# Twelve of 32 sums in high and low part, eight low parts on GpSimd, a seventh pair by DMA, and no loop over blocks

### What is the reference?

```python
h = pe[ids]
h = h + attention(layernorm(h), W, b)        # recurrent, over 256 tokens
x = layernorm(h)
top_p = two largest of softmax(x @ Wg), divided by their sum
out = 0
for i in range(2):
    w_in = x * top_p[..., i:i+1]
    g = gelu(einsum('btd,edf->ebtf', w_in, W1) + b1, exact)
    out = out + einsum('ebtf,efd->btd', g, W2) + b2_sum
h = h + out
```

### What does the change do?

Chunks 3, 7, ..., 31 stay split, and chunks 6, 14, 22 and 30 are split as well. The low parts of the first eight are made on GpSimd, three steps behind its additions, those of the other four on VectorE. Four buffers hold high and low parts instead of two. The pair 24, 25 is summed by DMA, so that GpSimd adds 18 chunks of a block. The blocks are written out one after the other instead of in a loop. Two tiles of the start-up share the memory of the ring of products.

```diff
-DMA_SUMS = (0, 4, 8, 12, 16, 20)
+DMA_SUMS = (0, 4, 8, 12, 16, 20, 24)
...
-SPLIT_CHUNKS = range(3, CHUNKS, 4)
-SPLIT_BUFS = 2
-HI_LAG, LO_LAG = 2, 4
+POOL_LOW = [c for c in range(CHUNKS) if c % 4 == 3]
+DVE_LOW = [c for c in range(CHUNKS) if c % 8 == 6]
+SPLIT_CHUNKS = sorted(POOL_LOW + DVE_LOW)
+SPLIT_BUFS = 4
+HI_LAG, LO_LAG, POOL_LO_LAG = 2, 4, 3
...
-        tab_xn = sb("tab_xn", [tab_p, tab_tiles, D])
-        tab_xnT = sb("tab_xnT", [P, tab_tiles, tab_p])
+        tab_xn = ring_flat[0:tab_p, 0:tab_tiles * D].rearrange("p (j d) -> p j d", j=tab_tiles)
+        tab_xnT = ring_flat[:, tab_tiles * D:tab_tiles * (D + tab_p)].rearrange("p (j r) -> p j r", j=tab_tiles)
...
-            eng, body = body_of
-            body(0, 0)
-            body(1, 1)
-            with eng.Fori(1, blocks // 2 - 1) as j:
-                body(j * 2, 0)
-                body(j * 2 + 1, 1)
-            body(blocks - 2, 0, rows_left=False)
-            body(blocks - 1, 1, rows_left=False, front_left=False)
+            _, body = body_of
+            for b in range(blocks):
+                body(b, b % 2, rows_left=b < blocks - 2, front_left=b < blocks - 1)
...
+            def pool_low(b, c):
+                n = SPLIT_CHUNKS.index(c)
+                pool.wait_ge(s_hi_ok, b * len(SPLIT_CHUNKS) + (n + 1))
+                pool.tensor_tensor(s_lo[:, n % SPLIT_BUFS, :], sum_slot(c), s_hi[:, n % SPLIT_BUFS, :].bitcast(F32),
+                                   ALU.subtract).then_inc(s_lo_pool_ok, 1)
...
                     if c - DMA_RUN in DMA_SUMS:
                         dma_add(b, c - DMA_RUN)
+                    if c - POOL_LO_LAG in POOL_LOW:
+                        pool_low(b, c - POOL_LO_LAG)
+                    elif CHUNKS + c - POOL_LO_LAG in POOL_LOW and not first(b):
+                        pool_low(b - 1, CHUNKS + c - POOL_LO_LAG)
...
-                    if c - LO_LAG in SPLIT_CHUNKS:
+                    if c - LO_LAG in DVE_LOW:
                         s_low(b, c - LO_LAG)
...
-                    te.wait_ge(s_lo_ok, b * len(SPLIT_CHUNKS) + (n + 1))
+                    te.wait_ge(s_hi_ok, b * len(SPLIT_CHUNKS) + (n + 1))
+                    if c in DVE_LOW:
+                        te.wait_ge(s_lo_ok, b * len(DVE_LOW) + (DVE_LOW.index(c) + 1))
+                    else:
+                        te.wait_ge(s_lo_pool_ok, b * len(POOL_LOW) + (POOL_LOW.index(c) + 1))
```

More of the change, by code:

```diff
@@ L65 @@
 MIX_AT = [MIX_ORDER.index(c) for c in range(CHUNKS)]
-SPLIT_CHUNKS = range(3, CHUNKS, 4)
-SPLIT_BUFS = 2
-HI_LAG, LO_LAG = 2, 4
+POOL_LOW = [c for c in range(CHUNKS) if c % 4 == 3]
[3 more added lines that the diff above has]
+HI_LAG, LO_LAG, POOL_LO_LAG = 2, 4, 3
+W2_PLACE = {c: n for n, c in enumerate(POOL_LOW + DVE_LOW)}
+W2_RUNS = [(slice(W2_PLACE[r[0]], W2_PLACE[r[0]] + len(r)), slice(r[0], r[-1] + 1, r[1] - r[0])) for r in (POOL_LOW, DVE_LOW)]
 SCORE_W = 3 * P
@@ L165, in build @@
         tab_rstd = sb("tab_rstd", [tab_p, tab_tiles])
-        tab_xn = sb("tab_xn", [tab_p, tab_tiles, D])
-        tab_xnT = sb("tab_xnT", [P, tab_tiles, tab_p])
+        tab_xn = ring_flat[0:tab_p, 0:tab_tiles * D].rearrange("p (j d) -> p j d", j=tab_tiles)
+        tab_xnT = ring_flat[:, tab_tiles * D:tab_tiles * (D + tab_p)].rearrange("p (j r) -> p j r", j=tab_tiles)
+        assert tab_tiles * (D + tab_p) <= (SLOTS - TAB_SLOTS) * BLK
         ids = sb("ids", [P, blocks * TILES], I32)
@@ L257, in build @@
         z_ok, zs_ok, g_ok, s_ok = sem("z_ok"), sem("zs_ok"), sem("g_ok"), sem("s_ok")
-        dma_sum_ok = sem("dma_sum_ok")
+        dma_sum_ok, s_lo_pool_ok = sem("dma_sum_ok"), sem("s_lo_pool_ok")
         w2_hi_ok, w2_lo_ok, s_hi_ok, s_lo_ok = sem("w2_hi_ok"), sem("w2_lo_ok"), sem("s_hi_ok"), sem("s_lo_ok")
@@ L277, in run_blocks @@
         def run_blocks(body_of):
-            eng, body = body_of
-            body(0, 0)
-            body(1, 1)
-            with eng.Fori(1, blocks // 2 - 1) as j:
-                body(j * 2, 0)
-                body(j * 2 + 1, 1)
-            body(blocks - 2, 0, rows_left=False)
-            body(blocks - 1, 1, rows_left=False, front_left=False)
+            _, body = body_of
+            for b in range(blocks):
+                body(b, b % 2, rows_left=b < blocks - 2, front_left=b < blocks - 1)
         def first(b, n=1):
-            return isinstance(b, int) and b < n
+            return b < n
         def tab_bank(j):
@@ L455, in _ @@
             run_blocks((pool, body))
+            for c in range(CHUNKS - POOL_LO_LAG, CHUNKS):
+                if c in POOL_LOW:
+                    pool_low(blocks - 1, c)
         @block.scalar
@@ L545, in _ @@
             act.wait_ge(w2_in, 16)
-            round_off(w2_hi[:], w2_sb[:, SPLIT_CHUNKS.start:SPLIT_CHUNKS.stop:SPLIT_CHUNKS.step, :], w2_hi_ok)
+            for part, chunks in W2_RUNS:
+                round_off(w2_hi[:, part, :], w2_sb[:, chunks, :], w2_hi_ok)
             for k in range(TOPK):
@@ L746, in _ @@
             top_two(0)
-            low(w2_lo[:], w2_sb[:, SPLIT_CHUNKS.start:SPLIT_CHUNKS.stop:SPLIT_CHUNKS.step, :], w2_hi[:], w2_hi_ok, 1, w2_lo_ok)
+            for n, (part, chunks) in enumerate(W2_RUNS):
+                low(w2_lo[:, part, :], w2_sb[:, chunks, :], w2_hi[:, part, :], w2_hi_ok, n + 1, w2_lo_ok)
             gates(0)
@@ L757, in body @@
                     scale(b, par, c)
-                    if c - LO_LAG in SPLIT_CHUNKS:
+                    if c - LO_LAG in DVE_LOW:
                         s_low(b, c - LO_LAG)
-                    elif CHUNKS + c - LO_LAG in SPLIT_CHUNKS and not first(b):
+                    elif CHUNKS + c - LO_LAG in DVE_LOW and not first(b):
                         s_low(b - 1, CHUNKS + c - LO_LAG)
@@ L784, in _ @@
             for c in range(CHUNKS - LO_LAG, CHUNKS):
-                if c in SPLIT_CHUNKS:
+                if c in DVE_LOW:
                     s_low(blocks - 1, c)
@@ L884, in mix @@
                 if c in SPLIT_CHUNKS:
-                    mm = passes(acc[par][:], w2_hi[:, n, :], w2_lo[:, n, :], s_hi[:, n % SPLIT_BUFS, :],
+                    mm = passes(acc[par][:], w2_hi[:, W2_PLACE[c], :], w2_lo[:, W2_PLACE[c], :], s_hi[:, n % SPLIT_BUFS, :],
                                 s_lo[:, n % SPLIT_BUFS, :], **ends)
@@ L955, in body @@
                         if c == LAG and first(b):
-                            te.wait_ge(w2_lo_ok, 1)
+                            te.wait_ge(w2_lo_ok, len(W2_RUNS))
                         mix(b, par, MIX_ORDER[c - LAG])
```

### What did one profiled run look like?

One profiled execution on the slowest core, in us unless ns is written; L12 is line 12 of the kernel. 1 busy time (PEld: TensorE's weight loads), 2 busy tenths in 40 slices (PEclk: granted clock), 3 DMA queues, 4 the chain that ended last, 5 costly groups with the idle time before them and its releaser, 6 DMA issues.

```text
span 924.2 us, 13187 instructions
## 1 busy us (share of the span) xinstructions
PE 894.4 (97%) x3502; PEld 602.0 (65%) x3502; DVE 831.5 (90%) x1261; ACT 705.5 (76%) x820; POOL 631.1 (68%) x607
## 2 busy tenths in 40 slices
PE   6679999999999999999999999999999999999998
PEld 4456666666666676665666666666666667666664
DVE  5789989999889999899989998899988999999996
ACT  2468878787877878687786888778787787887884
POOL 3448777776767877577674777668676787756755
PEclk9899999999999999999999999999999999999999
DMA  7744253543525354252543526254352535423351
GB/s 229 149 102 95 67 126 69 126 92 69 111 61 125 69 125 91 59 112 52 121 90 69 111 60 134 61 118 98 68 108 64 125 69 125 91 46 79 69 104 34
DMA packets 42964, 87.13 MB, mean 94 GB/s; under 512 B 11885, under 2 KB 22129, under 8 KB 42914
## 3 DMA queue, kind: packets, MB, share of 16 engines
q0 software_dynamic: 18752, 66.33, 35.0%
q1 hardware_dynamic: 24162, 20.30, 7.7%
HBM read 29.47 MB, written 6.82 MB: 39 GB/s over the span
## 4 chain that ended last, share of the span: by engine, by line
PE 86%; DVE 6%; issue 4%; POOL 1%; DMA 1%; ACT 1%; DVEq 0%; ACTq 0%; POOLq 0%
PE acc L888 33%; PE z L793 12%; PE z L795 12%; PE z L794 12%; PE acc L794 3%; PE acc L795 3%; DVE ring L683 3%; PE acc L793 3%; PE even L800 2%; PE odd L851 1%; DVE s_lo L595 1%; PE even L821 1%; PE odd L835 1%; DVE w_lo L595 1%; PE odd L836 1%
## 5 line engine op out<-in xcount | busy, mean ns | idle before, releaser
L494 ACT ACTIVATE ring<-ring,cols 128x1024 f32<-128x1024 f32 x512 | 572.6, 1144 | 166.6 <-DVE ring L683 166.4
L683 DVE TENSOR_TENSOR ring<-z,w_raw 128x1024 f32<-128x1024 f32 x512 | 602.1, 1214 | 53.3 <-PE z L795 21.0
L397 POOL TENSOR_TENSOR ring<-ring 128x512 f32<-128x512 f32 x320 | 443.3, 1430 | 209.3 <-ACT ring L494 127.0
L888 PE MATMUL acc<-ring,w_sb 128*128 128x512 f32 x768 | 392.1, 593 | 0.0
L793 PE MATMUL z<-x_hi,w_hi 128*128 128x512 f32 x512 | 335.7, 656 | 1.4 <-DVE w_lo L595 0.9
L795 PE MATMUL z<-x_hi,w_lo 128*128 128x512 f32 x512 | 203.1, 397 | 0.0
L794 PE MATMUL z<-x_lo,w_hi 128*128 128x512 f32 x512 | 203.0, 397 | 0.0
L888 PEld LDWEIGHTS acc<-ring,w_sb 128*128 128x128 f32 x768 | 145.1, 189 | 36.4 <-issue 2.4
L793 PEld LDWEIGHTS z<-x_hi,w_hi 128*128 128x128 f32 x512 | 97.7, 191 | 85.3 <-issue 58.7
L794 PEld LDWEIGHTS z<-x_lo,w_hi 128*128 128x128 f32 x512 | 98.0, 191 | 73.4 <-issue 69.5
L595 DVE TENSOR_TENSOR s_lo<-ring,s_hi 128x512 fp32r<-128x512 f32 x128 | 114.4, 893 | 7.8 <-ACT s_hi L462 7.8
(11 more groups left out here) (113 smaller groups left out, 562.1 us busy)
## 6 DMA issues: line engine op xcount, KB each, us to landing
ring<-ring POOLq DMA_DIRECT2D x96, 512.0 KB, 4.6
w_raw<-gate_by_token SPq DMA_DIRECT2D x15, 512.0 KB, 3.6
out_h<-w_raw SPq DMA_DIRECT2D x16, 256.0 KB, 2.3
row_q_k_v_by_id<-ring SPq DMA_DIRECT2D x5, 448.0 KB
w_raw<-in_L_ffn_W SPq DMA_DIRECT2D x1, 2048.0 KB, 8.3
rows<-row_q_k_v_by_id,ids_now POOLq DMA_INDIRECT x60, 4.1
ring<-in_L_tok_pe SPq DMA_DIRECT2D x2, 280.0 KB
row_q_k_v_by_id<-ring SPq DMA_DIRECT2D x5, 52.0 KB
```

Of the source, the lines that this page charges most:

```text
L397: pool.tensor_tensor(sum_slot(c), sum_slot(c), part_slot(c), ALU.add).then_inc(s_ok, 1)
L494: act.activation(both_slots(c), both_slots(c), ACT.Gelu, bias=b1_col[:, c:c + 1]).then_inc(g_ok, 1)
L683: dve.tensor_tensor(both_slots(c), both, gate_all[:, par], ALU.mult).then_inc(zs_ok, 1)
L888: mm = te.matmul(acc[par][:], w2_sb[:, c, :], sum_slot(c), **ends)
```

### What were the times without the change?

| what | value |
|---|---|
| profiled execution, its time | 926.04 us |
| its span in the trace | 924.2 us |
| TensorE (PE) matmul busy | 894.4 us, 97% |
| VectorE (DVE) busy | 831.5 us, 90% |
| ScalarE (ACT) busy | 705.5 us, 76% |
| GpSimd (POOL) busy | 631.1 us, 68% |
| chain that ended last | PE 86%, DVE 6%, issue 4%, POOL 1%, DMA 1%, ACT 1% |
| mean granted TensorE clock | 0.993 of full speed |

### What was predicted before the run?

TensorE, busy for 97% of the span, was taken to bound the kernel: 926.3 - 10.2 (four more splits a block) + 1.4 (given back) = 917.5 us, range 909 to 934.

### Did it help?

The kernel now needs 8.7% more time.

The changed kernel takes 1007.27 us (median of 4 runs, 1004.41 to 1009.96) against 926.19 us before, a ratio of 1.0875 (95% interval 1.084 to 1.091): 81 us slower, and far outside the predicted range of 909 to 934 us.

A forecast was written before the change was run, and what follows sets the result against it.

The forecast's parts named there:

- TensorE's gain: On TensorE, four more split chunks in each of 16 blocks, each 0.16 us shorter than an unsplit one: 10.2 us less.
- Unrolling is worth about 0: At the loop's end, TensorE's rows showed no cost, so writing the blocks out was taken to gain about 0.
- VectorE's relief of 57 us: VectorE loses 64 low parts of 0.893 us, 57 us of its 831.5; off the path, but shortening delays behind its bursts.
- GpSimd's load: GpSimd gains 128 low parts (177 us) and DMA issues (15 us), loses 32 additions (44 us): 779 us, some 85% busy.
- a small part: Share of TensorE's 10.2 us saving expected to be given back: 1.4 us added to the forecast time.
- the strongest way to the other side: TensorE waits for GpSimd's low parts about 1.5 us a block, 24 us in all, giving 940 us; chance of slower 0.30.

### Why was the prediction wrong?

It forecast 917.5 us and the kernel took 1007.27. The main cause is the place of GpSimd's eight low parts per block. The same kernel without them takes 906.45 us, so they cost 100.8 us. Each stands on GpSimd between the addition of one chunk, with its DMA issue, and the addition that ScalarE's next rounding waits for; ScalarE makes the rounding ahead of the next gelus, and the next addition waits for such a gelu. This closes a loop of 6.57 us for four chunks (a low part is 1.31 us of it), and of 7.9 and 9.0 us where GpSimd's gathers and pow operations stand in it as well. A subtraction of the same size that nobody reads, at the same place, gives the loop too: 966.96 us in one run, with turns that add up to 56.8 us for a block, against 53.2 us for a block without low parts. The other 40.3 us come with the reading of the low parts: TensorE waits for them directly (70.8 us in the trace, which includes time that the loop would have taken anyway), its clock is lower behind such waits, and once a block its late matmuls hold up VectorE's search for the two best experts, for which GpSimd waits in its turn (50.3 us, against 6.5 us where nobody reads the low parts). With the same work but the low part one step earlier, beside ScalarE's gelu instead of in line with it, the kernel takes 940.10 us.

Point by point:

- **TensorE's gain came out as predicted, once GpSimd's low parts were gone.** The prediction had 64 chunks x 0.16 us = 10.2 us. The kernel with everything but GpSimd's low parts is 9.9 us faster than the kernel before with only its blocks written out (916.34 - 906.45), and most of its blocks take 53.16 us against 53.83 us, which is 0.67 us for four more splits; a split step takes 1.39 us in its trace. The two kernels differ in VectorE's low parts, ScalarE's roundings and a DMA pair too, so the 9.9 us are the sum of all of this.
- **"Unrolling is worth about 0" was wrong.** Blocks written out, with the buffers that go with it, give 9.9 us, from 926.24 to 916.34 us. The prediction looked for the cost in TensorE's rows at the loop's end. What shows it is the length of a block: 54.84 to 54.96 us for four blocks with a loop's end in the kernel before, 53.84 us written out. About 4.3 us of the 9.9 are these ends. Another 4.9 us lie in a single block in which TensorE waited for a slow low part of VectorE, and its tie to the loop was not shown.
- **VectorE's relief of 57 us was mis-sized.** The page has 114.4 us in 128 low parts before and 106.5 us in 64 after: 8 us. The 0.893 us of one before is no constant. It became 1.664 us with GpSimd's operations beside it; with GpSimd's low parts gone the mean was 0.779 us, and with them one step earlier, the same work, 0.929 us.
- **GpSimd's load was counted, its order was not.** The prediction worked out 779 us of work, 85% of the span, and took what was left as room. The work came out at 752.3 us, and the engine idled a quarter of the span. The step that failed is the term for what is given back, "a small part", 1.4 us: it measured 100.8 us. The prediction named TensorE's wait for late low parts as the strongest way to the other side, and the stretch of gathers and pow operations as the place; both came, with a wait of 2.67 us right behind that stretch in the trace. But it sized the wait at 1.5 us a block, 24 us in all, where the direct wait was 70.8 us, and it did not see the loop through ScalarE, which cost 60.5 us where nobody read the low parts.

By these differences the change is -9.9 us for the blocks written out, -9.9 us for the splits and the rest, and +100.8 us for GpSimd's low parts. They are differences between four kernels in a row, so they must add up to the measured 81 us, and that they do is no further evidence.

Two things are open. With the low part one step earlier 33.7 us of the cost remain, and TensorE's time for a block shows them in several places, ahead of the attention scores, behind the normalisation and at the block's end; what makes each was not isolated. And the move of the low parts alone, with eight splits and six DMA pairs, cost 66.7 us in one run, with the four more splits and the seventh pair 100.8 us; that more roundings on ScalarE lengthen the wait in the loop would fit, but was not tried.

### What carries over to other kernels?

Before moving work to an engine that is 68% busy, write down the loop that passes through it: what stands, in its program order, between an input and the output that another engine needs to produce the next input. An operation inside such a loop lengthens every turn by its whole length, and what a turn takes beyond the bottleneck's pace is lost. One step earlier in the order, beside another engine's work instead of in line with it, most of that was gone here (67 of 101 us, for one constant). And test parts of a bundle alone: the two good parts here, 9.9 us each, were hidden under a third.

### What did the hardware show that was not expected?

VectorE's low part and GpSimd's addition, both on two inputs in SBUF, get in each other's way. In the timeline of after, GpSimd's addition and VectorE's low part (start us, us, instruction):

```profile
556.89 1.61 POOL L403 TENSOR_TENSOR ring<-ring 128x512 f32<-128x512 f32 x1
...
557.08 1.99 DVE L609 TENSOR_TENSOR s_lo<-ring,s_hi 128x512 fp32r<-128x512 f32 x1 [2.02 <-ACT s_hi L475]
```

The same two engines in the kernel before, where GpSimd has five additions in a row, and TensorE behind them:

```profile
417.14 6.54 POOL L397 TENSOR_TENSOR ring<-ring 128x512 f32<-128x512 f32 x5
...
420.16 4.08 DVE L595 TENSOR_TENSOR s_lo<-ring,s_hi 128x512 fp32r<-128x512 f32 x1
...
424.30 0.50 PE L793 MATMUL acc<-s_hi,w_hi 128*128 128x512 f32 x1 [1.59 <-DVE s_lo L595]
```

The low parts end at 559.07 and 424.24 us, 0.57 and 0.56 us after the additions beside them (558.50 and 423.68). The shortest low part on VectorE took 0.68 us in all in the changed kernel, so most of it seems to run only when GpSimd's operation is over. Additions of GpSimd in a row, without a pause, made one low part 3.4 us longer than that. The multiplication by the gates, which reads one input from PSUM, kept its mean of 1.21 to 1.22 us in every run. The Trainium skill, GPSIMD Engine Reference, section Key points, says that GpSimd shares its SBUF interfaces with VectorE and that they contend when a VectorE instruction has two SBUF inputs; this case's trace agrees, with 0.68 us growing to 2.0 and 4.1 us. The Trainium skill, GPSIMD Engine Reference, section Engine selection, has GpSimd about two times slower in elementwise operations with two inputs; here the median was 1.30 us on GpSimd (in the run with the low part one step earlier) against 0.69 us on VectorE before, a factor of 1.9.

A loop's end had no wait of its own beyond tenths of a microsecond on TensorE (2.0 us in five waits for ScalarE's copy of k, the longest 0.5), and still four of five blocks were 0.9 to 1.0 us longer with it than the blocks beside them.
